# A graph layer with pre-LayerNorm: who scales the LayerNorm rows, when that starts, and how deep the 2-wide steps are

**Trace summary.** The page is one execution under the profiler, slowest core; times in us unless marked ns, Lnnn a source line. Parts: engine busy times, 40 slices in busy tenths (PEclk is TensorE's granted clock), DMA queues, the critical chain, the costliest instruction groups (busy, mean ns, idle before and its releaser), DMA issues.

```text
span 773.3 us, 7777 instructions
## 1 busy us (share of the span) xinstructions
PE 733.7 (95%) x3120; PEld 595.4 (77%) x3120; DVE 619.8 (80%) x297; ACT 526.0 (68%) x375; POOL 129.4 (17%) x86
## 2 busy tenths in 40 slices
PE   4899999999999999999999999999999999999997
PEld 3677777777777777888887888888888888888884
DVE  4778787878787877889877998888888888788885
ACT  5767676767676766676667777666666767677664
POOL 2444444444444444000000000000000000000000
PEclk9899999999999999999999999999999999999999
DMA  8999898999988887899999999999999999899993
GB/s 324 426 339 359 347 354 338 353 341 343 345 345 345 342 333 313 328 390 410 383 379 418 422 410 413 382 391 378 394 382 380 394 388 376 327 374 403 407 340 149
DMA packets 35604, 281.59 MB, mean 364 GB/s; under 512 B 4080, under 2 KB 4464, under 8 KB 11248
## 3 DMA queue, kind: packets, MB, share of 16 engines
q1 hardware_dynamic: 35568, 281.10, 92.9%
HBM read 276.89 MB, written 4.19 MB: 364 GB/s over the span
## 4 chain that ended last, share of the span: by engine, by line
PE 51%; issue 19%; POOL 16%; DMA 7%; DVE 3%; ACT 2%; SPq 1%; POOLq 0%; ACTq 0%; DVEq 0%
PE banks L444 50%; POOL z_sb L235 11%; DMA raw<-adj 7%; POOL rstd L227 5%; DVE low L416 3%; ACT high L308 2%; PE banks L462 0%; POOLq L72 0%; PE banks L464 0%; PE banks L463 0%; SPq L160 0%; SPq L179 0%; DVE sum_low L377 0%; ACT relu_out L279 0%; DVE x_sb L384 0%
## 5 line engine op out<-in xcount | busy, mean ns | idle before, releaser
L416 DVE TENSOR_TENSOR low<-raw,high 128x3072 fp32r<-128x3072 f32 (+1 forms) x190 | 570.1, 3004 | 110.0 <-PE banks L444 68.5
L308 ACT ACTIVATE high<-raw 128x3072 fp32r<-128x3072 f32 (+1 forms) x190 | 471.1, 2488 | 143.8 <-DMA raw<-adj 118.4
L444 PE MATMUL banks<-high,h_high 128*128 128x512 f32 x1024 | 272.0, 397 | 33.9 <-ACT h_high L256 22.8
L444 PE MATMUL banks<-high,h_low 128*128 128x512 f32 x1024 | 276.1, 402 | 0.0
L444 PE MATMUL banks<-low,h_high 128*128 128x512 f32 x1024 | 266.8, 393 | 1.2 <-DVE low L416 1.1
L444 PEld LDWEIGHTS banks<-high,h_high 128*128 128x128 f32 x1024 | 192.6, 189 | 82.2 <-issue 28.7
L444 PEld LDWEIGHTS banks<-high,h_low 128*128 128x128 f32 x1024 | 199.6, 195 | 42.9
L444 PEld LDWEIGHTS banks<-low,h_high 128*128 128x128 f32 x1024 | 194.6, 191 | 45.1 <-DVE low L416 3.9
L235 POOL TENSOR_SCALAR z_sb<-x_sb,neg_mean,rstd 128x128 f32<-128x128 f32 x64 | 90.6, 1426 | 1.8
L256 ACT ACTIVATE h_high<-z_sb 128x512 fp32r<-128x512 f32 (+2 forms) x17 | 10.3, 604 | 90.7 <-POOL z_sb L235 90.6
L227 POOL TENSOR_TENSOR rstd<-var_eps,minus_half 128x4 f32<-128x4 f32 (+2 forms) x17 | 38.4, 2260 | 166.5 <-DVE var_eps L353 166.5
(11 more groups left out here) (17 smaller groups left out, 28.7 us busy)
## 6 DMA issues: line engine op xcount, KB each, us to landing
raw<-adj SPq DMA_DIRECT2D x127, 1536.0 KB, 8.4
raw<-adj SPq DMA_DIRECT2D x63, 1024.0 KB, 6.5
x_sb<-x_blocks SPq DMA_DIRECT2D x16, 256.0 KB, 6.4
out_blocks<-x_sb SPq DMA_DIRECT2D x16, 256.0 KB, 7.6
x_sb<-x_rows SPq DMA_DIRECT2D x15, 256.0 KB, 9.0
raw<-adj SPq DMA_DIRECT2D x4, 512.0 KB, 6.9
raw<-adj SPq DMA_DIRECT2D x2, 256.0 KB, 3.4
x_sb<-x_rows SPq DMA_DIRECT2D x1, 192.0 KB, 3.3
```

What stands on the lines that cost most here:

```text
L308: nc.scalar.activation(high[:, t % HIGH_SLOTS, 0:columns(t)], raw[:, t % RAW_SLOTS, 0:columns(t)], ACT.Copy).then_inc(high_ready, 1)
L416: nc.vector.tensor_tensor(low[:, t % LOW_SLOTS, 0:columns(t)], raw[:, t % RAW_SLOTS, 0:columns(t)], high[:, t % HIGH_SLOTS, 0:columns(t)]. ...
L444: return nc.tensor.matmul(banks[:, FIRST_BANK[g] + c, :], h[:, (t - FIRST_STEP[g]) * DEPTHS[g] + k, :], tile[:, slot, at:at + BANK], start ...
```

**Starting point.**

- measured, median of 3: 775.92 us (775.54 to 781.69)
- profiled execution, its own time: 775.09 us
- its span: 773.3 us
- TensorE busy (products): 733.7 us, 95%
- VectorE busy: 619.8 us, 80%
- ScalarE busy: 526.0 us, 68%
- GpSimd busy: 129.4 us, 17%
- DMA: 281.59 MB, mean 364 GB/s
- TensorE idle for h_high, 15 waits: 22.8 us

**Reference program.**

```python
# x: 8192 x 128, adj: 8192 x 8192, W: 128 x 128, b: 128, all float32
m, v = mean(x, axis=-1), var(x, axis=-1)
h = maximum((x - m) / sqrt(v + 1e-5), 0)
out = x + relu(adj @ (h @ W) + b)
```

**Change tried.** The shift, scale and rectification of each k-tile become one ScalarE activation, relu(rstd * x + shift), where VectorE computes shift = neg_mean * rstd for a batch; GpSimd keeps the power alone. ScalarE then copies z to h_high in fp32r. Mean, squares, power and shift of a batch are issued about eight steps ahead of its use instead of four, and its ScalarE work is spread over four steps. The x loads are issued one batch earlier. The 2-wide groups take three k-tiles a step (22 steps, the last with one k-tile) instead of two (32 steps), and the six drains that fall in them start at steps 3, 6, 8, 11, 13, 16 instead of every fourth. The host packs adj to match.

```diff
...
 
 
 WIDTHS = [6, 2, 6, 2]
-DEPTHS = [1, 2, 1, 2]
+DEPTHS = [1, 3, 1, 3]
 FIRST_BLOCK = [0, 6, 8, 14]
 FIRST_BANK = [0, 6, 0, 6]
-STEPS = [TILES // d for d in DEPTHS]
+STEPS = [-(-TILES // d) for d in DEPTHS]
 FIRST_STEP = [sum(STEPS[:g]) for g in range(len(WIDTHS))]
 ALL_STEPS = sum(STEPS)
 LAST = ALL_STEPS - 1
...
 Z_SLOTS = 2
 
 
-DRAIN_AT, DRAIN_EVERY = 3, 4
-PROJECT_AFTER, RELU_AFTER, STORE_AFTER = 1, 5, 10
+DRAIN_AT = [3, 6, 8, 11, 13, 16]
+PROJECT_AFTER, RELU_AFTER, STORE_AFTER = 1, 4, 9
 OUT_SLOTS = 2
 EPS = 1e-5
 
...
     return max(g for g in range(len(WIDTHS)) if FIRST_STEP[g] <= t)
 
 
+def depth_of(t):
+
+    g = group_of(t)
+    return min(DEPTHS[g], TILES - (t - FIRST_STEP[g]) * DEPTHS[g])
+
+
 def x_slot(j):
 
     return max(j - 1, 0) % X_SLOTS
...
 
     for g in range(len(WIDTHS) - 1):
         for c in range(WIDTHS[g]):
-            if FIRST_STEP[g + 1] + DRAIN_AT + c * DRAIN_EVERY + after == t:
+            if FIRST_STEP[g + 1] + DRAIN_AT[c] + after == t:
                 return FIRST_BLOCK[g] + c
     return None
 
...
         var_eps = sb("var_eps", [P, TILES])
         minus_half = sb("minus_half", [P, TILES])
         rstd = sb("rstd", [P, TILES])
+        shift = sb("shift", [P, TILES])
         W_sb = sb("W_sb", [P, P])
         W_high = sb("W_high", [P, P], F32R)
         W_low = sb("W_low", [P, P], F32R)
...
         squared = sem("squared")
         var_ready = sem("var_ready")
         rstd_ready = sem("rstd_ready")
+        shift_ready = sem("shift_ready")
         z_ready = sem("z_ready")
         h_high_ready = sem("h_high_ready")
         h_low_ready = sem("h_low_ready")
...
 
         def columns(t):
             g = group_of(t)
-            return WIDTHS[g] * DEPTHS[g] * BANK
+            return WIDTHS[g] * depth_of(t) * BANK
 
         def landed(t):
 
...
 
         def x_landed_count(j):
             return 16 * len([i for i in range(1, j + 1) if x_slot(i) == x_slot(j)])
-
-        def tiles_before(j):
-            return BATCHES[j][0]
 
         @block.sync
         def _(sp):
...
                     load_x(1)
                 if i == 1:
                     load_x(2)
+                if i == 2:
+                    load_x(3)
             sp.dma_start(W_sb[:, :], W).then_inc(params_landed, 16)
             sp.dma_start(bias[:, :], b).then_inc(params_landed, 16)
             for t in range(1, ALL_STEPS):
                 g = group_of(t)
                 s = t - FIRST_STEP[g]
-                if g == 0 and s % 4 == 1 and s // 4 + 3 < len(BATCHES):
-                    load_x(s // 4 + 3)
+                if g == 0 and s % 4 == 1 and s // 4 + 4 < len(BATCHES):
+                    load_x(s // 4 + 4)
                 if t >= RAW_SLOTS:
 
                     sp.wait_ge(low_ready, t - RAW_SLOTS + 1)
...
                 pool.wait_ge(var_ready, j + 1)
                 nc.gpsimd.tensor_tensor(rstd[:, first:end], var_eps[:, first:end],
                                         minus_half[:, first:end], ALU.pow).then_inc(rstd_ready, 1)
-                pool.wait_ge(rstd_ready, j + 1)
-
-                if j >= 3:
-                    pool.wait_ge(h_low_ready, BATCHES[j - Z_SLOTS][1])
-                for t in range(first, end):
-                    cols = slice(t % 4 * P, t % 4 * P + P)
-                    nc.gpsimd.tensor_scalar(z_sb[:, x_slot(j) % Z_SLOTS, cols],
-                                            x_sb[:, x_slot(j), cols],
-                                            neg_mean[:, t:t + 1], rstd[:, t:t + 1],
-                                            ALU.add, ALU.mult).then_inc(z_ready, 1)
 
         @block.scalar
         def _(act):
...
                                          bias=neg_mean[:, t:t + 1],
                                          accum_out=sum_squares[:, t:t + 1]).then_inc(squared, 1)
 
-            def rectify(j):
+            def rectify(j, tiles):
+                act.wait_ge(shift_ready, j + 1)
+
+                if j >= 3:
+                    act.wait_ge(h_low_ready, BATCHES[j - Z_SLOTS][1])
+                for t in tiles:
+                    cols = slice(t % 4 * P, t % 4 * P + P)
+                    nc.scalar.activation(z_sb[:, x_slot(j) % Z_SLOTS, cols], x_sb[:, x_slot(j), cols],
+                                         ACT.Relu, bias=shift[:, t:t + 1],
+                                         scale=rstd[:, t:t + 1]).then_inc(z_ready, 1)
+
+            def rectified_high(j):
                 first, end = BATCHES[j]
                 act.wait_ge(z_ready, end)
                 at = first % 4
                 nc.scalar.activation(h_high[:, first:end, :],
                                      z_sb[:, x_slot(j) % Z_SLOTS, at * P:(at + end - first) * P]
                                      .rearrange("p (t d) -> p t d", d=P),
-                                     ACT.Relu).then_inc(h_high_ready, 1)
+                                     ACT.Copy).then_inc(h_high_ready, 1)
 
             def opening(i):
                 start = sum(OPENING[:i])
...
 
             square(0, range(0, 1))
             opening(0)
-            rectify(0)
+            rectify(0, range(0, 1))
+            rectified_high(0)
             opening(1)
             square(1, range(1, 4))
             opening(2)
-            rectify(1)
+            rectify(1, range(1, 4))
+            rectified_high(1)
             opening(3)
             act.wait_ge(params_landed, 32)
             nc.scalar.activation(W_high[:, :], W_sb[:, :], ACT.Copy).then_inc(W_high_ready, 1)
+            square(2, range(4, 8))
+            square(3, range(8, 10))
             for t in range(1, ALL_STEPS):
                 g = group_of(t)
                 s = t - FIRST_STEP[g]
...
                     nc.scalar.activation(high[:, t % HIGH_SLOTS, 0:columns(t)],
                                          raw[:, t % RAW_SLOTS, 0:columns(t)],
                                          ACT.Copy).then_inc(high_ready, 1)
-                j = (t - 1) // 4 + 2
-                if g == 0 and j < len(BATCHES):
-                    first = BATCHES[j][0]
-                    if t % 4 == 1:
-                        square(j, range(first, first + 2))
-                    if t % 4 == 2:
-                        square(j, range(first + 2, first + 4))
-                    if t % 4 == 0:
-                        rectify(j)
+                if g == 0:
+
+                    if t % 4 == 0 and t // 4 + 3 < len(BATCHES):
+                        j = t // 4 + 3
+                        square(j, range(BATCHES[j][0], BATCHES[j][0] + 2))
+                    if t % 4 == 1 and t // 4 + 3 < len(BATCHES):
+                        j = t // 4 + 3
+                        square(j, range(BATCHES[j][0] + 2, BATCHES[j][1]))
+                    if t % 4 >= 2 and t // 4 + 2 < len(BATCHES):
+                        j = t // 4 + 2
+                        at = BATCHES[j][0] + (t % 4 - 2) * 2
+                        rectify(j, range(at, at + 2))
+                        if t % 4 == 3:
+                            rectified_high(j)
                 n = drained_at(t, 0)
                 if n is not None:
                     act.wait_ge(products_done, FIRST_STEP[group_of(t)])
...
                 nc.vector.tensor_scalar(var_eps[:, first:end], sum_squares[:, first:end], 1.0 / P, EPS,
                                         ALU.mult, ALU.add).then_inc(var_ready, 1)
 
+            def shifted(j):
+                first, end = BATCHES[j]
+                dve.wait_ge(rstd_ready, j + 1)
+                nc.vector.tensor_tensor(shift[:, first:end], neg_mean[:, first:end], rstd[:, first:end],
+                                        ALU.mult).then_inc(shift_ready, 1)
+
             def rectified_low(j):
                 first, end = BATCHES[j]
                 at = first % 4
                 dve.wait_ge(h_high_ready, j + 1)
-                nc.vector.scalar_tensor_tensor(h_low[:, first:end, :],
-                                               z_sb[:, x_slot(j) % Z_SLOTS, at * P:(at + end - first) * P]
-                                               .rearrange("p (t d) -> p t d", d=P),
-                                               0.0, h_high[:, first:end, :].bitcast(F32),
-                                               ALU.max, ALU.subtract).then_inc(h_low_ready, end - first)
+                nc.vector.tensor_tensor(h_low[:, first:end, :],
+                                        z_sb[:, x_slot(j) % Z_SLOTS, at * P:(at + end - first) * P]
+                                        .rearrange("p (t d) -> p t d", d=P),
+                                        h_high[:, first:end, :].bitcast(F32),
+                                        ALU.subtract).then_inc(h_low_ready, end - first)
 
             def opening(i):
                 start = sum(OPENING[:i])
...
 
             mean(0)
             variance(0)
+            shifted(0)
             rectified_low(0)
             opening(0)
             mean(1)
             opening(1)
             variance(1)
```

(49 more changed lines are left out.)

**Outcome.** The edit saved 5.9% of the run time.

The changed kernel takes 731.82 us (median of 4, 731.23 to 732.04) where the kernel before takes 777.03 us beside it: a ratio of 0.9407, interval 0.9365 to 0.9449. Its profiled span is 730.2 us against 773.3.

A forecast was written before the change was run, and what follows sets the result against it. TensorE, not kept fed in the first group, should bound the kernel: 32 us from 15 batches, about 5 from the first, less 2.5 in the opening, about 1 elsewhere, giving about 740 us; likeliest 739, range 729 to 752.

The forecast's parts named there:

- the pause and the low clock: First group: TensorE idles 1.93 us for h_high, then six products take 2.76 us, the clock loss belonging to the same wait.
- 18.4 us a batch: First group: a batch of four steps, 72 products, takes 18.4 us before the change where 16.3 would do.
- 32 us for the 15 batches: First group: 15 batches save 2.1 us each, 32 us.
- 5 us for the slow first one: First group: the slow first batch after the opening saves about 5 us.
- No new limit: Per batch, ScalarE would hold 14.9 us and VectorE 15.3, both under 16.3, VectorE narrowly.
- 402 were said to be needed: Transfers must bring 6.55 MB per batch, 402 GB/s, just what the fed stretch shows.
- strongest way to a slower kernel: ScalarE, VectorE and transfers lock step, batch stays 18.4 us, opening and drains add 8: 784 us; slower over 1%, chance 0.02.
- The opening: Kernel start: pays back about 2.5 us for six squares and a second mean ahead of the first cast.
- the tail and the three-deep steps: Tail and 2-wide groups: change about 1 us, as those groups already keep TensorE full.

**Why the prediction was right, and where a term was wrong.**

**The cause.** The kernel became 45 us faster mainly because TensorE no longer waits in the first group for the rectified rows of each batch (h_high). Before, a batch's power and four GpSimd scalings took about 8 us one after the other, after statistics begun only four steps ahead; TensorE paused at 15 batches, 22.8 us in all, and behind the first pause and every second one after it the clock stood at its lower level (1.2 GHz; granted 0.57 of full speed in a 4 us stretch in which only 13 products ran). After, from 60 us on, it runs 178 products per 40 us at a granted clock of 1.00, without idle time. Either half of the chain's cure is enough: the changed kernel with GpSimd scaling again, and the batch begun eight steps ahead, took 732.25 us; the kernel before with only the scaling moved to ScalarE, the batch begun four steps ahead and the 2-wide groups untouched, took 738.06 us. That second time is what the changed kernel takes when only its 2-wide groups are put back to two k-tiles a step, 738.39 us. So the wait and the clock lost behind it are some 37 us (775.59 to 738.06), and the three-deep steps are the other 6.6 us.

**That the pause and the low clock were one loss was right, for every second batch.** The prediction read one wait of 1.93 us and took the slow products behind it as part of its price. The waits alternated between 1.93 and 0.87 us, and the slow products came behind the longer ones alone. TensorE's idle time fell by 23.9 us and its busy time by 19.2 us with the same number of products; by the mean clock (0.979 before, 0.998 after) an estimated 15 us of the 19 are the clock.

**The batch was sized a little short.** 18.4 us a batch before and 16.3 after were forecast, 2.1 us saved on each. The 18.4 came from 157 products counted in a 40 us window, which does not hold whole batches. From wait to wait, 73.27 to 148.48 us, four batches took 75.2 us: 18.8 us each. After, a batch takes four steps of 4.08 us, 16.3 us, so each saves 2.5 us. All 15, from the first products that used the first of them to the end of the first group, took 282.6 us before (34.41 to 317.0) and 244.8 us after (33.48 to 278.3), 37.8 us less; the wait of 3.27 us ahead of the first of them went too. That is 41.1 us, where the forecast had 32 us for the 15 batches and 5 us for the slow first one. The 5 us had no row behind it; the first batch took 20.3 us (34.41 to 54.74), and with the wait ahead of it that one gave 7.3 us, where its share of the 32 and the 5 make 7.1. So the miss lies in the other 14.

**No new limit appeared, though two came close.** ScalarE was put at 14.9 us a batch and VectorE at 15.3; from 60 to 220 us they are busy 91% each, about 14.8 and 14.9 us of 16.3. Transfers run at a share of 0.99 to 1.01 and 398 to 411 GB/s where 402 were said to be needed. The prediction's strongest way to a slower kernel, in which ScalarE, VectorE and the transfers hold each other up, did not come: between 20 and 700 us TensorE is never idle. The Trainium skill, "SBUF — State Buffer", section "SBUF: two separate sides", gives the DMA ports a peak of about 436 GB/s; the highest of the 40 slices here, 426 GB/s before and 427 after, lie under it, and the highest of the 4 us stretches read, 437 GB/s before the change, is at it.

**The opening was sized right.** 2.5 us were to be paid back for work moved ahead of the first steps. Before, the fifth step's first products could have started at 31.14 us but for their wait of 3.27 us; after, they start at 33.48 us: 2.3 us. The first product of the second step starts at 19.50 us instead of 17.91, behind a wait of 1.91 us, and a stretch of low clock follows (0.96 from 20 to 60 us).

**The term that failed: the 2-wide groups.** The prediction said that the tail and the three-deep steps change about 1 us, "as those groups already keep TensorE full". They are worth 6.6 us: with two-deep steps put back, and the timing of the drains with them, the kernel takes 738.39 us and not 731.82; three-deep steps alone on the kernel before give 769.35 us beside 776.47. The error was to look at TensorE's busy share in those groups and not at the transfers. With two-deep steps the four slots hold pieces of 1 MB, and when the third group asks for 1.5 MB a step, TensorE idles 2.15 us of 8; with the residual loads and stores cut to an eighth, and the steps still two-deep, the kernel takes 731.05 us and the pause is gone. So the transfers, not the number of steps, set that price; that the bytes held in the slots are the reserve that was missing is argued, not shown by a run.

**The sum.** For the first group it gave 34.5 us (32 and 5, less 2.5), where the traces have 38.7 us; 1.9 us of that was lost again behind it as long as the steps stayed two-deep. With some 4 us short there and 5.6 us short in the 2-wide groups, the forecast of about 740 us and the given 739 us were 7 to 8 us too long, though the time lies inside the range of 729 to 752 us.

**What to carry to other kernels.**

When an engine waits at regular intervals for a small serial chain, compare the chain's length with the time it was given: starting it earlier was worth as much here as moving its slowest part to another engine, and cost 2.3 us in the opening. Count the clock lost behind the pauses as part of the price, here an estimated 15 us beside 24 us of idle time. Size a repeated piece of work from one of its marks to the next and not from a count in a window. Where transfers run close to what TensorE consumes, the bytes that the slots hold may be the reserve: look at the change from one stage to the next, where small pieces in a fixed number of slots leave the next stage short, even when every stage by itself looks full.

**What the runs showed of the hardware that was not expected.**

In these traces GpSimd waits while VectorE subtracts one SBUF tensor from another. In the kernel before, 29 of its powers and scalings began inside one of the long subtractions, and none ended before it did: they end 0.32 to 0.87 us behind it. The power of a 128x4 tile takes 1.01 us when it starts in the gap before a subtraction and 4.14 us when it starts just behind the start of a subtraction of 3.36 us; its median is 1.007 us in the changed kernel and 4.137 us where ScalarE scales four steps ahead, as there the order of the work puts it right behind the start of a subtraction. One 128x128 scaling takes 0.44 us at best and up to 4.19 us, and one that began inside a subtraction took 3.12 us and ended 0.31 us behind it. The Trainium skill, "SBUF — State Buffer", section "SBUF: two separate sides", says of the port pair that VectorE and GpSimd share that it is "an exclusive lock, not a bandwidth split", taken by whichever starts first, for a whole instruction, when VectorE has two SBUF inputs against a GpSimd instruction that reads SBUF. For GpSimd these traces agree: by that rule the GpSimd half of the old chain was slow because of VectorE and not by its own work. The other way round they show next to nothing of it: subtractions that began while a power of 1.01 us was still in work, as at 103.30 us with GpSimd scaling eight steps ahead, took 3.36 us all the same, and the longest of any run took 3.52 us. None of this decided the time: with GpSimd scaling, and its work begun eight steps ahead, the kernel took 732.25 us beside 731.82.
